# TensorE's token stage as a loop of eight tiles, eight places for x, slots read in four copies

## The diff under test

TensorE's 32 unrolled token tiles become 8 unrolled ones and a loop of three passes over 8 tiles. x has eight places: four in `rows`, four in `more_x`, which shares its memory with the outputs of the first three early tiles. SyncE issues eight loads of x ahead of the first wait. The load of `cond_w` moves from SyncE's queue to ScalarE's, the four of the gate weights from ScalarE's to GpSimd's, and the gate weights' product stands behind tile 3. An early tile's slots are read from the table four times, one for each quarter of the partitions, so that each partition holds the four slots that it needs, and VectorE works out the quarter rows from them alone; `share` and `part` are gone. The order of `route`, `early` and `scatter_early` on GpSimd changes, `read_first` comes earlier on SyncE, and the read of the whole table and what follows it on ScalarE and VectorE move ahead of `relu` of tile 3 and `finish_early(4)`.

```diff
--- before.py
+++ after.py
@@ -90,10 +90,11 @@
             wgc = lend("wgc", [R, NB, E])
             LT = lend("LT", [P, P])
             ident = lend("ident", [P, P])
-            o_first = lend("o_first", [P, FIRST, D])
+            more_x = lend("more_x", [P, G, D])
             negs = lend("negs", [1, P])
             from_q = lend("from_q", [P, EARLY, Q], U32)
             spread = lend("spread", [P, P])
+            o_first = more_x[:, 1:1 + FIRST, :]
         w_lo = sb("w_lo", [P, 4 * HALF], F32R)
         ys = sb("ys", [P, G, D])
         raw = sb("raw", [P, RAW, H])
@@ -105,7 +106,7 @@
         idx_row = sb("idx_row", [P, COLS], U32)
         idx_g = sb("idx_g", [P, 2, Q], U32)
         idx_s = sb("idx_s", [P, OS], U32)
-        first = sb("first", [P, EARLY], U32)
+        first = sb("first", [P, EARLY, Q], U32)
         first_f = sb("first_f", [P, EARLY])
         first_to = sb("first_to", [P, EARLY], U32)
         behind = sb("behind", [P, EARLY])
@@ -199,7 +200,7 @@
         psX = pb("psX", [P, BANK])
         total_at, from_at = slice(Q * E, Q * E + E), slice(0, Q)
-        s_xin = [sem(f"s_xin{i}") for i in range(G)]
+        s_xin = [sem(f"s_xin{i}") for i in range(2 * G)]
         s_xout = [sem(f"s_xout{i}") for i in range(G)]
         s_yout = [sem(f"s_yout{i}") for i in range(G)]
         s_raw0 = [sem(f"s_raw0{i}") for i in range(RAW)]
@@ -208,7 +209,7 @@
         s_sc = [sem(f"s_sc{i}") for i in range(NG)]
         s_first = [sem(f"s_first{i}") for i in range(EARLY)]
         s_yx = [sem(f"s_yx{i}") for i in range(2)]
-        s_part, s_spread, s_from = sem("s_part"), sem("s_spread"), sem("s_from")
+        s_from = sem("s_from")
         s_yg = [sem(f"s_yg{i}") for i in range(2)]
         s_cond, s_cw, s_cw2, s_gw, s_gr, s_gb = sem("s_cond"), sem("s_cw"), sem("s_cw2"), sem("s_gw"), sem("s_gr"), sem("s_gb")
         s_fill, s_spare, s_const, s_clr, s_dve = sem("s_fill"), sem("s_spare"), sem("s_const"), sem("s_clr"), sem("s_dve")
@@ -230,13 +231,17 @@
         SPLITS = {5: 0, 7: 1, 10: 2, 13: 3, 16: 4, 19: 5, 23: 6, 26: 7}
-        GATE = {G * g + 5: g for g in range(NG - 1)}
         GATE2 = {G * g + 6: g for g in range(NG - 1)}
         UNSTACK = {G * g + 7: g for g in range(NG - 1)}
         RANKS = {G * g + 9: g for g in range(NG - 2)}
-        READS = {17: 0, 22: 1, 26: 2, 30: 3}
-        PART = {22: 0, 26: 1, 30: 2}
-        SHARE = {23: 0, 27: 1, 31: 2}
+        READS = {16: 0, 20: 1, 24: 2, 28: 3}
+        FROM = {20: 0, 24: 1, 28: 2, 31: 3}
+        X = 2 * G
+        def x_at(s):
+            return rows[:, s, :] if s < G else more_x[:, s - G, :]
@@ -271,17 +276,19 @@
             @block.sync
             def _(sp):
                 def load(n):
-                    sp.dma_start(rows[:, n % G, :], x_rows[n * P:(n + 1) * P, :]).then_inc(s_xin[n % G], 16)
+                    sp.dma_start(x_at(n % X), x_rows[n * P:(n + 1) * P, :]).then_inc(s_xin[n % X], 16)
                 def store(n):
-                    sp.wait_ge(s_xin[n % G], n // G * 16 + 16)
-                    sp.dma_start(out[n * P:(n + 1) * P, :], rows[:, n % G, :]).then_inc(s_xout[n % G], 16)
+                    sp.wait_ge(s_xin[n % X], n // X * 16 + 16)
+                    sp.dma_start(out[n * P:(n + 1) * P, :], x_at(n % X)).then_inc(s_xout[n % G], 16)
                 def read_first(t):
                     sp.wait_ge(s_sc[t], LAND)
-                    sp.dma_start(first[:, t:t + 1], slots_at[:, t:t + 1],
-                                 allow_slow_non_contiguous=True).then_inc(s_first[t], 16)
+                    for q in range(Q):
+                        sp.dma_start(first[q * R:(q + 1) * R, t, :], slots_by[:, :, t],
+                                     allow_slow_non_contiguous=True).then_inc(s_first[t], 16)
                 def load_bias(e):
                     sp.dma_start(bias[:, bass.ds((e % 2) * H, H)],
@@ -299,19 +306,19 @@
                                  x_rows[at, :].rearrange("(o r) d -> r o d", o=2)).then_inc(s_copy[c % 2], 16)
                 sp.dma_start(cond, itok).then_inc(s_cond, 16)
-                sp.dma_start(cw[0:C, :, :], cond_w.rearrange("n c d -> c n d")).then_inc(s_cw, 16)
-                for n in range(G):
+                for n in range(X):
                     load(n)
                 for a in range(Q):
                     sp.dma_start(gb[:, a * E:(a + 1) * E], gate_b.rearrange("(o e) -> o e", o=1)).then_inc(s_gb, 16)
                 for n in range(NTILE):
                     if n in STORES:
                         store(n)
-                    else:
+                    elif n + X < NTILE:
                         sp.wait_ge(s_y, n + 1)
-                        load(n + G)
+                        load(n + X)
                     if n in READS:
                         read_first(READS[n])
+                sp.wait_ge(s_y, NTILE - 2)
                 copy(0)
                 copy(1)
@@ -319,13 +326,13 @@
                 sp.wait_ge(s_split, KD)
                 load_bias(0)
                 read_first(4)
-                for c in range(2, 7):
-                    copy(c)
+                copy(2)
+                copy(3)
                 read_first(5)
-                for c in range(7, 11):
+                for c in range(4, 8):
                     copy(c)
                 read_first(6)
-                for c in range(11, len(left)):
+                for c in range(8, len(left)):
                     copy(c)
                 sp.wait_ge(s_alo, EARLY)
                 sp.wait_ge(s_bias, 16)
@@ -369,6 +376,9 @@
                 own(nc.gpsimd.memset(zero, 0.0))
                 pool.dma_start(y_dram[0:1, :], zero).then_inc(s_spare, 16)
                 pool.dma_start(slots_at, spare.bitcast(U32)).then_inc(s_fill, 16)
+                for q in range(Q):
+                    pool.dma_start(wgc[:, q * KD:(q + 1) * KD, :],
+                                   gate_w.rearrange("(k q i) e -> q i k e", k=KD, q=Q)[q]).then_inc(s_gw, 16)
                 def load_first(k):
@@ -459,25 +469,24 @@
                 load_first(7)
                 route(1)
                 route(2)
-                route(3, range(1))
                 early(0)
-                route(3, range(1, 2))
+                route(3)
                 early(1)
                 route(4)
+                route(5)
                 early(2)
-                route(5)
+                route(6)
                 early(3)
+                early(4)
                 pool.wait_ge(s_pad, 16)
                 scatter_early(0)
-                route(6)
-                early(4)
+                route(7)
                 early(5)
                 scatter_early(1)
-                route(7)
                 early(6)
                 scatter_early(2)
-                for s in range(G):
-                    pool.wait_ge(s_xout[s], 16 * (len(STORES) // G))
+                pool.wait_ge(s_y, NTILE - G)
                 pool.wait_ge(s_idx, 1)
                 gather(tile(0, EARLY))
                 gather(tile(0, EARLY + 1))
@@ -503,47 +512,39 @@
             @block.tensor
             def _(pe):
-                def product(n):
-                    s = n % G
-                    pe.wait_ge(s_xin[s], n // G * 16 + 16)
-                    pe.wait_ge(s_bd, (n + 1) * PAIR)
-                    if n >= 2:
+                def product(n, j):
+                    pe.wait_ge(s_xin[j], (n - j) * (16 // X) + 16)
+                    pe.wait_ge(s_bd, n * PAIR + PAIR)
+                    if not (isinstance(n, int) and n < 2):
                         pe.wait_ge(s_yc, n - 1)
                     for h in range(D // BANK):
-                        last = nc.tensor.matmul(psO[n % 2][:, h * BANK:(h + 1) * BANK], bd[:, s, :],
-                                                rows[:, s, h * BANK:(h + 1) * BANK], start=True, stop=True)
+                        last = nc.tensor.matmul(psO[j % 2][:, h * BANK:(h + 1) * BANK], bd[:, j % G, :],
+                                                x_at(j)[:, h * BANK:(h + 1) * BANK], start=True, stop=True)
                     last.then_inc(s_y, 1)
-                def gate(g, half):
+                def gate(g, odd, half):
                     if half == 0:
-                        if g:
+                        if not (isinstance(g, int) and g == 0):
                             pe.wait_ge(s_LT, g)
                         pe.wait_ge(s_turn, g * G + G)
                     for b in range(half * (NB // 2), (half + 1) * (NB // 2)):
                         j = b % Q
-                        last = nc.tensor.matmul(psG[j * R:(j + 1) * R, 0:P], wgb[:, b, :], turned[:, g % 2, b, :],
+                        last = nc.tensor.matmul(psG[j * R:(j + 1) * R, 0:P], wgb[:, b, :], turned[:, odd, b, :],
                                                 start=(b < Q), stop=(b >= NB - Q), skip_group_check=True,
                                                 tile_position=(0, j * R))
                     if half:
```

(134 more changed lines are left out.)

## What the kernel has to compute

```python
W = weights[condition]
y = jnp.einsum('bct,bcd->bdt', x, W)          # x is (64, 64, 1024), W is (64, 64, 64)
logits = y @ W_gate + b_gate
_, top_idx = jax.lax.top_k(logits, 2)
y_all = jax.nn.relu(jnp.einsum('bsd,edh->bseh', y, W_e) + b_e)
out = x + jnp.take_along_axis(y_all, top_idx[..., None], axis=2).mean(axis=2)
```

## Baseline

| what | before |
|---|---|
| time, median of 3 runs | 893.73 us (892.38 to 894.67) |
| the profiled execution: its time | 898.03 us |
| the profiled execution: its span | 896.0 us |
| TensorE busy | 854.1 us (95%), 4104 matmuls |
| of it the expert products, line 573 | 342.3 + 340.9 + 340.9 us over 3312 matmuls, each counted from its start to its modelled end, so the sum is more than the busy time |
| VectorE, ScalarE, GpSimd busy | 412.3, 256.7, 512.3 us |
| chain of waits: share of TensorE, of DMA, of GpSimd | 76%, 12%, 4% |
| mean granted TensorE clock | 0.985 |

### Profiler output for the unedited kernel

How to read it: one execution, slowest core, us unless ns; L and a number is a source line. 1 busy time by engine, 2 the same in 40 slices (tenths; PEclk the granted TensorE clock), 3 DMA queues, 4 the chain that set the end, 5 groups by cost and what they waited for, 6 DMA issues and landing times.

```text
span 896.0 us, 16451 instructions
## 1 busy us (share of the span) xinstructions
PE 854.1 (95%) x4104; PEld 676.5 (76%) x4105; DVE 412.3 (46%) x548; ACT 256.7 (29%) x310; POOL 512.3 (57%) x559
## 2 busy tenths in 40 slices
PE   7799995999999999999999999999999999999992
PEld 4444574888878888888888888888888888888882
DVE  5688863446733373335533373336433733333320
ACT  4566410124511151123321241115111511222210
POOL 2176777757567666654675556555655565555410
PEclk9999997999999999999999999999999999999996
DMA  6999999878966586545854495547664664444333
GB/s 227 418 415 407 372 300 312 270 212 236 299 172 127 107 255 163 111 94 132 248 118 94 94 285 113 104 99 217 166 117 94 187 126 101 89 100 101 71 48 47
DMA packets 53064, 162.35 MB, mean 181 GB/s; under 512 B 13306, under 2 KB 13818, under 8 KB 53018
## 3 DMA queue, kind: packets, MB, share of 16 engines
q0 software_dynamic: 26464, 76.74, 40.0%
q1 hardware_dynamic: 20298, 67.91, 21.0%
q10 hardware_dynamic: 6272, 17.34, 4.9%
HBM read 106.73 MB, written 70.42 MB: 198 GB/s over the span
## 4 chain that ended last, share of the span: by engine, by line
PE 76%; DMA 12%; POOL 4%; issue 3%; DVE 3%; POOLq 0%; ACT 0%; ACTq 0%; SPq 0%; DVEq 0%
PE psO L573 73%; DMA rows<-in_x 4%; PE psO L513 2%; POOL rows L419 2%; DMA out<-in_x 1%; DMA out<-ys,first_to 1%; DMA out<-rows,first_to 1%; DMA first<-slot_table 1%; DMA slot_table<-toks,idx_all 1%; DVE turned L821 1%; POOL slot_table L391 1%; DMA out<-rows,idx_s 1%; DMA wgc<-in_L_ffn_W_gate 1%; PE psG L525 0%; POOL raw L405 0%
## 5 line engine op out<-in xcount | busy, mean ns | idle before, releaser
L573 PE MATMUL psO<-w_hi,a_hi 128*128 (+1 forms) x1104 | 342.3, 391 | 0.6 <-DVE a_lo L971 0.6
L573 PE MATMUL psO<-w_hi,a_lo 128*128 (+1 forms) x1104 | 340.9, 390 | 0.0
L573 PE MATMUL psO<-w_lo,a_hi 128*128 (+1 forms) x1104 | 340.9, 390 | 0.0
L419 POOL DMA_INDIRECT rows<-y_rows,idx_g x248 | 257.6, 1039 | 106.6 <-issue 52.4
L573 PEld LDWEIGHTS psO<-w_lo,a_hi 128*128 128x128 f32 x1104 | 207.9, 188 | 43.4
L573 PEld LDWEIGHTS psO<-w_hi,a_lo 128*128 128x128 f32 x1104 | 207.8, 188 | 43.4
L573 PEld LDWEIGHTS psO<-w_hi,a_hi 128*128 128x128 f32 x1104 | 207.2, 189 | 44.1 <-issue 1.7
L971 DVE TENSOR_TENSOR a_lo<-ys,a_hi 128x1024 fp32r<-128x1024 f32 x62 | 75.9, 1225 | 113.9 <-ACT a_hi L704 113.9
L692 ACT ACTIVATE ys<-ys 128x1024 f32<-128x1024 f32 x33 | 35.0, 1061 | 261.1 <-DVE ys L933 261.1
L692 ACT ACTIVATE rows<-rows 128x1024 f32<-128x1024 f32 x33 | 35.0, 1060 | 250.6 <-DVE rows L933 250.6
L933 DVE TENSOR_TENSOR ys<-psO,bias 128x1024 f32<-128x1024 f32 x33 | 40.3, 1221 | 128.9 <-PE psO L573 117.5
(11 more groups left out here) (129 smaller groups left out, 333.9 us busy)
## 6 DMA issues: line engine op xcount, KB each, us to landing
raw<-in_L_ffn_W_e SPq DMA_DIRECT2D x56, 512.0 KB, 6.3
rows<-in_x SPq DMA_DIRECT2D x32, 512.0 KB, 8.8
y_rows<-ys ACTq DMA_DIRECT2D x32, 512.0 KB
out<-in_x SPq DMA_DIRECT2D x14, 1024.0 KB
bias<-in_L_ffn_b_e SPq DMA_DIRECT2D x8, 512.0 KB, 7.5
rows<-y_rows,idx_g POOLq DMA_INDIRECT x248, 2.9
raw<-in_L_ffn_W_e POOLq DMA_DIRECT2D x4, 512.0 KB, 9.8
bias<-in_L_ffn_W_e POOLq DMA_DIRECT2D x4, 512.0 KB, 8.9
```

Of the source, the lines that this page charges most:

```text
L419: pool.indirect_dma_start(out=rows[:, slot, a * DQ:(a + 1) * DQ], out_offset=None, in_=y_parts[0:(1 + TOK) * Q, :], in_offset=bass.Indirec ...
L573: last = nc.tensor.matmul(ps[:, h * BANK:(h + 1) * BANK], a[:, p, k * P:(k + 1) * P], w[:, bass.ds(slot + (k * H + h * BANK), BANK)], star ...
```

## Forecast, written ahead of the run

TensorE was taken to bound the kernel after about 150 us, but the gathers from tile 7 on to limit the gain to the index's 6 to 8 us: 893.7 - 7 = 886.7, predicted 887 us, range 880 to 894.

## Measured

Slower: a run takes 0.53% more time than it did.

The changed kernel takes 898.28 us (median of 8 runs, 897.72 to 899.52) where the kernel before takes 893.38 us (8 runs, 892.38 to 895.19). The ratio is 1.0053, interval 1.0042 to 1.0064: it is slower by 4.9 us. 887 us was forecast.

What follows compares the result with a forecast made beforehand.

Steps and rivals of the forecast that it cites:

- TensorE no longer stands in that queue: up to 11.5 us.: Middle of early tile 2: removing the `share` product ends a 9.1 us wait and 2 to 2.5 us of half clock.
- TensorE will wait for those tiles by a few us.: Early tiles 2 and 3: gathers come behind one more group of 8 DMAs, about 10 us, on GpSimd.
- The strongest way to the other side: Early tiles 2 and 3: later gathers and four slot reads make it 898 us; slower had chance 0.12.
- two waits of 7 us or so: Early tiles 2 and 3: TensorE's waits in the slower case, where it had one of 9.1 us.
- The end moves by what that chain moves.: Gathers from tile 7 on, behind the index at 183.78 us: a 0.6 us `a_lo` wait shows no slack.
- 6 to 8 us: The index's move: 4 us of GpSimd's slack and the 2 to 3 us of the front.
- 4 us free from 165 to 185 us: GpSimd's slack: busy 12.28 of 20 us with 12 indirect DMAs at 1.3 us each, about 4 us free.
- Eight places fill that gap, of which I count 2 to 3.: Front, 10 to 15 us: DMA at 0.23 of capacity, four places full; 3.9 us to fill, 2 to 3 counted.

Runs made afterwards that it cites:

- the old start: Changed kernel with early_lo(5) ahead of the table's wait, cond_w loaded by SyncE before x, gate weights by ScalarE's queue and multiplied before tile 0: 892.82 us.
- a second pair: The kernel of the old start with TensorE's loop, 892.82 us, against the same kernel with TensorE's token stage written out, 893.93 us.

## Afterwards

### Why the prediction was wrong

The main cause of the measured outcome is one position in VectorE's program. The change put the subtraction that makes `a_lo` of early tile 5 behind the wait for the read of the whole slot table, so TensorE stood for 5.4 us (175.7 to 181.1 us) with the tile's other half ready since 173.0 us, and then ran at 1.2 GHz until about 187 us. With that one operation back ahead of the wait, and all else of the change kept, the kernel took 892.9 us instead of 898.3, and the kernel before took 893.85 us beside it: the whole loss. The traces of the changed kernel and its variants agree within 2 us: where tile 5 started at 181.11 us the span was 897.5 us (the changed kernel), at 181.34 us 897.3 (four places for x), at 179.23 us 894.3 (TensorE's loop unrolled), and at 175.65 us 890.3 (the subtraction back ahead). With the subtraction ahead and a further change, it was 177.29 and 893.8 us (tile 5 gathered first), 174.77 and 891.0 (the old start), 175.97 and 889.3 (the old start, unrolled). That the gain forecast did not come either has a second cause: with the subtraction in its place TensorE still waited 2.8 us for tile 5, because GpSimd had eight slot writes ahead of its gathers. With four of those writes left out that wait was gone, and the kernel took 888.2 us.

Point by point:

- "TensorE no longer stands in that queue: up to 11.5 us." This is the stop of 9.1 us and its half clock in the middle of early tile 2. It was there and was removed. The five copies of x ahead of the slot read hardly held it, though: the last of these slots was written at 137.1 us, and the read went out at 137.53 us. In the changed kernel GpSimd issues these writes from 110.66 us on, where it was 121.89 us before. Two new stops, 3.0 us ahead of early tile 3 and 5.4 us ahead of tile 5, took it all back. In the traces, from 136 to 200 us, TensorE was short of the full rate by 12.3 us before and by 13.8 us after. A wait of the engine that bounds the kernel is worth its length only if what it needs next is ready. Here it was not: with the slots of tile 5 read earlier in the kernel before, and nothing else changed, the stop moved to the slots of tile 6 (7.7 us), which GpSimd was writing until 147.2 us, and the time was 895.3 us.
- "TensorE will wait for those tiles by a few us." Those tiles were early tiles 2 and 3, and this is the step that failed: the new waits were priced at a few us and tile 5 was not among them. Tile 2 had no wait and tile 3 one of 3.0 us, but tile 5 had one of 5.4 us. I followed GpSimd's order to tiles 2 and 3 only, though the change put the last group's eight slot writes ahead of the gathers of tile 5 too, and I took the move of the index as a gain. I did not ask what the index was moved ahead of: VectorE's `early_lo(5)` and ScalarE's `early_hi(5)` both went behind the table. The strongest way to the other side had 898 us, by "two waits of 7 us or so" for tiles 2 and 3. The time came, but by luck: the waits were shorter, and the longer one stood at another tile for another reason.
- "The end moves by what that chain moves." Wrong as well. The index came 4.9 us earlier (178.93 instead of 183.78 us), the gathers from tile 7 on 3.7 us earlier (182.94 instead of 186.67 us), and the time rose. The "6 to 8 us" for this move were also not the sum of their terms: 4 us and 2 to 3 us make 6 to 7. With four slot writes left out, and the stop ahead of tile 5 thereby gone, the kernel took 888.2 us, against 892.9 us with all writes, though these gathers started no earlier (181.92 and 180.89 us). A wait of 0.6 us at one tile did not show that the chain had no slack at the others.
- GpSimd's pace was seen, and priced too low. I counted 4 us free from 165 to 185 us. In the kernel before they are one idle stretch at its end, behind the gathers of all early tiles, in which GpSimd waits for the index:

```profile
185.60 0.28 POOL L415 COPY idx_g<-idx_all 128x4 uint32 x1 [4.97 <-issue]
```

In the changed kernel GpSimd issues an indirect DMA each 1.3 us almost without a pause from 57 to 173 us, and what each early tile needs is among them. With `early_lo(5)` in its place, taking four of the writes out (5.2 us) gave 4.7 us of time.

- "Eight places fill that gap, of which I count 2 to 3." They filled it (DMA share 1.04 from 10 to 15 us, was 0.23), and it was worth nothing: with four places the kernel took 898.8 us, with eight 898.3. The first four copies of y came 0.8 to 1.4 us earlier than in the trace before, and at tile 6 the copy came 1.4 us later (30.30 instead of 28.91 us). The chain of waits of the changed kernel has two stores of y, 12.4 and 10.1 us long, ahead of what ScalarE does at 32 and 45 us. That the eight loads lengthen these stores is not shown: with four places the copy of tile 6 came at 29.85 us, only 0.45 us earlier. The Trainium skill's page Trainium Kernel Development and Optimization, section Key Constraints, has it that DMAs from the queues of SyncE, ScalarE and GpSimd all run on the same 16 engines and interleave; the trace fits that, with the share of those engines at 1.03 from 15 to 60 us while SyncE loads x and ScalarE stores y.
- TensorE's loop was thought to cost a little at most. Unrolling it gave 1.8 us once (896.5 instead of 898.3 us) and nothing in a second pair (892.8 with the loop, 893.9 without), so no cost is shown.

Left open: why the kernel with `early_lo(5)` in its place is not faster than the kernel before by the medians (892.9 and 893.85 us). In the two traces it is, by 5.7 us of span (890.3 and 896.0 us), with 5.8 us more of TensorE's work done from 136 to 200 us. But the traced execution of the kernel before, at 898.03 us, was 4.6 us above the median of its 8 runs, so most of that lead is over an unusually long execution. Executions of the kernel before can start sooner: its expert products began at 109.0 us in its trace and at 105.8 us in that of its variant with a slot read moved, and between 109.9 and 112.4 us in all changed kernels. These traces place a loss of the changed kernels ahead of 111 us. Loading the condition matrices first moved the first copy of y 1.3 us forward (11.72 to 10.47 us), and no gain was clear of the noise. VectorE's earlier wait for the first slots (0 to 4.0 us from trace to trace) may be a part of it; no run isolated it.

### What to carry to other kernels

Where an engine runs its program in order, moving a wait earlier moves everything that stands behind it. List the operations that it passes, on every engine on which it was moved, and ask of each who needs it next. A stop of the bounding engine that is taken away pays only as far as its suppliers are ahead. Look for a supplier that is never idle (here GpSimd, 1.3 us for each indirect DMA), and count what it must issue before each thing that is needed.

### What the runs showed of the hardware

- Stops cost more than their length. Behind the wait of 5.4 us the granted clock was 0.50 from 181 to 187 us (14 matmuls in 6 us), where 15 in 3 us are the full rate. In the trace with the subtraction put back ahead of the table's wait, TensorE's waits for `a_lo` were 4.4 us shorter than in the changed kernel's, 4.0 instead of 8.4 (2.6 us of it at tile 5, the rest at tile 3, which the edit does not reach), and 33 more matmuls, 7.4 us of work, fitted between 136 and 200 us. The Trainium skill's page TensorE: Matmul & The Clock Gate, section What's actually happening, names two states of this clock, 1.2 GHz and 2.4 GHz; the rows agree, with 0.50 here and 1.00 in undisturbed stretches.
- The time of a small read was not in its bytes. One column of the table, 128 slots of 4 bytes, took 10.68 us in the kernel before, and the whole table of 32,768 slots, read four times over, 11.55 us in the changed one; the DMA share was 1.03 from 140 to 145 us and 0.83 from 165 to 185 us.
- The load of the condition matrices took 6.5 us on ScalarE's queue, with the loads of x issued beside it on SyncE's, and ended at 7.4 us; issued on SyncE's queue ahead of the loads of x it ended at 5.6 us. It ended at 7.8 us with four loads of x as well, so four loads fewer did not bring it forward.
- Executions of one kernel differ from the first microseconds. The first copy of y came at 13.56 us in the trace before and at 10.53 us in that of its variant, whose program is the same up to there (only a slot read after 120 us was moved in it), and the lead of 3.0 us was still 3.2 us at the start of the expert products.
